# A recommender tower on eight cores: six tables looked up instead of five, two tiles of rows instead of three, pair dots, and VectorE work in quarter pieces

## The chip, the cores and the metric

The program runs on the 8 cores of one Trainium2 chip. Each core takes 256 of the 2048 samples; no core talks to another, but all read from the same memory at once. The metric is the device time in microseconds (us) of the slowest core. Of the kernel before there are 3 runs: median 116.03 us, 115.81 to 116.91.

## What is computed

For each sample, 32 embedding rows of 256 numbers are fetched from 32 tables (1000, 1250 or 12500 rows each), all 496 dot products of two different rows are taken, 16 dense features are appended, and three layers follow. Everything is float32.

```python
    e = jnp.stack([tbl_0[ids[:, 0]], tbl_1[ids[:, 1]], ... tbl_31[ids[:, 31]]], axis=1)
    dots = jnp.einsum('bnd,bmd->bnm', e, e)
    z = dots[:, iu, ju]                       # 496 pairs i < j
    h = jnp.concatenate([z, dense_ctx], axis=1)
    h = jnp.maximum(h @ W_top1 + b_top1, 0.0)     # 512 -> 512
    h = jnp.maximum(h @ W_top2 + b_top2, 0.0)     # 512 -> 256
    y = h @ W_top3                                # 256 -> 1
```

## The kernel before

**Two ways to fetch.** Five of the tables of 1000 rows (`LOOKED`) are read whole into `stage`, one megabyte each, and looked up with TensorE: ScalarE rounds half a table (a chunk) to its leading part (`part_hi`), VectorE makes the rest (`part_lo`, L536) and a one-hot matrix of the ids (`onehot`, L549), and TensorE multiplies (`look_up`, L398, 16 matmuls of 256 columns a chunk, two chunks a table). ScalarE stores the result into `XT`. The other 27 tables are joined into one, and GpSimd fetches their rows with 54 indirect DMAs of 128 rows each (L357), with a memset of `pace` before each one that spaces them out. Two gathers make a unit; TensorE turns a unit with four transposes (`turn_unit`, L378), and VectorE or ScalarE copies it to `XT`, feature by feature beside each other: `XT` is [depth, half, sample, feature].

**Dots.** When all looked-up tables are stored, TensorE takes the dot products (`dots`, L416): four samples (a quad, 4 x 32 = 128 columns) at once, `XT` as weights against itself, two matmuls of 128x128 a quad. Only the four 32x32 blocks on the diagonal are wanted. Four quads make a group, which VectorE and ScalarE copy to `Z` (L524, and L651 through `copy`), two blocks each.

**Tiles.** The rows are handled in three tiles of 128, 64 and 64 samples. When a tile's quads are done, VectorE transposes `Z` to `T` (`turn_z`, L565, with the predicated and diagonal copies L575 and L582), TensorE turns four blocks (`turn_c`, L433), ScalarE and VectorE copy these to `TT`, and TensorE runs the layers (L442, L454, L463) with ReLUs between. A tile of 64 has 64 moving columns in the layers; its number of matmuls is the same as that of a tile of 128.

**What sets the order.** One loop over the steps (one per unit) is written out on each engine. A step on TensorE is: the lookups of `LOOK_AT` (two chunks in each of the first five steps), the turn of the unit, then as many quads as are complete, then one stage of a tile (`TILE_AT`): turn, layer 1 in two halves, layer 2, layer 3. The last tile runs after the last dots, with nothing beside it.

SyncE's queue issues in program order: ids, the ids to look up (`ids_all`, broadcast to all partitions), the tables, then the dense features and the weights. Three stage buffers exist, so table n waits until table n-3 has been split (`load_table`, L313).

Of the kernel before, what the change touches and what calls it, by code (L numbers as in the profile page):

```python
# [25 lines left out]
ROWS = 2 * P  # L26

LOOKED = (1, 6, 18, 23, 24)
# [27 lines left out]
QUADS = ROWS // QUAD  # L56
TILE_QUADS = (Q, Q // 2, Q // 2)
TILES = len(TILE_QUADS)
TILE_END = tuple(sum(TILE_QUADS[:t + 1]) for t in range(TILES))
GROUP = 4  # L60
GROUPS = QUADS // GROUP
GROUPS_END = tuple(end // GROUP for end in TILE_END)
assert TILE_END[-1] == QUADS


def tile_of(q):
    return next(t for t in range(TILES) if q < TILE_END[t])


def first_of(t):  # L70
    return TILE_END[t] - TILE_QUADS[t]


def columns_of(t):
    return QUAD * TILE_QUADS[t]

# [32 lines left out]
def groups_until(step):  # L109
# [3 lines left out]

DONE_AT = tuple(next(step for step in range(UNITS) if quads_until(step) >= TILE_END[t]) for t in range(TILES - 1))
STAGES = ((None, None, "turn", "layer1a", "layer1b", "layer2", "layer3"),
          (None, "turn", "layer1a", "layer1b", "layer2", "layer3"))
TILE_AT = {DONE_AT[t] + k: (t, what) for t in range(TILES - 1) for k, what in enumerate(STAGES[t])}
assert len(TILE_AT) == sum(len(stages) for stages in STAGES) and max(TILE_AT) < UNITS
# [3 lines left out]
def by_dve(u):  # L122

    if u <= DOTS_FROM:

        return u in (DOTS_FROM - 2, DOTS_FROM)
    if any(done < u <= done + 2 for done in DONE_AT):

        return u == LAST_UNIT - 1
    return u % 2 == 0 and u != LAST_UNIT  # L130
# [26 lines left out]
def row_places():  # L157

    return [(tile_of(q), Q * j + q - first_of(tile_of(q))) for q in range(QUADS) for j in range(QUAD)]


def y_index():

    return [QUAD * first_of(t) + lane // Q * TILE_QUADS[t] + lane % Q for t, lane in row_places()]

# [23 lines left out]
def build(nc, ids, ids_looked, joined, tables, dense, w1, b1, w2, b2, w3, y):  # L189
# [5 lines left out]
    with ExitStack() as ctx:  # L195
# [26 lines left out]
        Z_first = sb("Z_first", [P, N_FEAT, Q])  # L222

        Z_late = stage[STAGE_RING - 1][:, 0:N_FEAT * Q // DEPTH, :].rearrange("p r (m q) -> p (r m) q", q=Q)
        Z = (Z_first, Z_first, Z_late)
# [5 lines left out]
        y_sb = sb("y_sb", [1, ROWS])  # L231
# [21 lines left out]
        turn_banks = [banks[0:3], banks[0:3], [xt_ps[0][:, :, :].rearrange("p h (k b) -> p (h k) b", b=P),  # L253
# [52 lines left out]
        def _(sp):  # L306
# [26 lines left out]
            sp.dma_start(y, y_sb[:, :]).then_inc(y_stored, 16)  # L333
# [28 lines left out]
        def _(pe):  # L362
# [42 lines left out]
            def dots(first, end):  # L405
                for q in range(first, end):
# [29 lines left out]
            def layer1(t, m, blocks):  # L436
                for k in blocks:
# [4 lines left out]
                    last = pe.matmul(banks[m][:, m, 0:columns_of(t)], w1_sb[:, k, m * P:(m + 1) * P], TT[:, k, 0:columns_of(t)],  # L442
# [4 lines left out]
            def layer2(t):  # L447
                for k in range(M1):
# [4 lines left out]
                    for m in range(M2):  # L453
                        last = pe.matmul(banks[H2_BANK[m]][:, m, 0:columns_of(t)], w2_sb[:, k, m * P:(m + 1) * P],  # L454
                                         h1[:, k, 0:columns_of(t)],
# [4 lines left out]
            def layer3(t):  # L460
                for k in range(M2):
                    pe.wait_ge((h2_by_act, h2_by_dve)[k], t + 1)
                    last = pe.matmul(banks[Y_BANK][0:1, 3, 0:columns_of(t)], w3_sb[:, k:k + 1], h2[:, k, 0:columns_of(t)],  # L463
# [5 lines left out]
            for step in range(UNITS):  # L469
# [7 lines left out]
                t, what = TILE_AT.get(step, (0, None))  # L477
                if what == "turn":
                    turn_c(t, EARLY_BLOCKS + LATE_BLOCKS)
                if what == "layer1a" and t == 0:  # L480
# [5 lines left out]
                if what == "layer2":  # L486
                    layer2(t)
# [296 lines left out]
```

## Time and profile before

| | before |
|---|---|
| median of 3 runs | 116.03 us |
| the profiled execution's own time | 115.87 us |
| its span (slowest core, core 7) | 114.1 us |
| spans of the 8 cores | 112.0 to 114.1 us |
| TensorE matmul / weight load busy | 82% / 79% |
| VectorE, ScalarE, GpSimd busy | 48%, 39%, 69% |
| DMA: bytes, mean | 14.64 MB, 128 GB/s |

The span is from the first to the last instruction; the time is 1.8 us more than the span. Names such as L416 are lines of the kernel. In the trace each float32 matmul of the program is two passes, each with a weight load of its own (the 128 matmuls of the dots are 256 entries); the lookup's matmuls, in a rounded type, are one pass each. A ScalarE copy has the line of a helper, L651, so its tile tells which copy it is. Spans of cores other than the slowest can be asked from the same execution.

### The profile page before, as it was taken

What the parts mean: (1) busy time and instruction counts of PE and PEld (TensorE: products, weight loads), DVE (VectorE), ACT (ScalarE), POOL (GpSimd) and SP (SyncE); (2) the same over time, 40 slices, a digit from 0 to 9 for tenths busy, and PEclk for the clock granted to TensorE, in tenths of its full rate; (3) what the DMA queues carried; (4) which work ended last, traced back from release to release, by engine and by line L of the source; (5) the groups of instructions that cost most, each with busy time, mean ns of one, the idle gap of its engine ahead of it and who ended that gap; (6) DMA issues with size and microseconds to landing.
All of it is one profiled execution on the core that took longest, in us unless ns stands there. A gap on an engine that the chain in (4) does not pass through costs nothing.

```text
span 114.1 us, 1954 instructions; the slowest of 8 cores (112.0 to 114.1 us)
## 1 busy us (share of the span) xinstructions
PE 93.9 (82%) x728; PEld 89.8 (79%) x728; DVE 54.6 (48%) x119; ACT 44.9 (39%) x120; POOL 78.7 (69%) x116
## 2 busy tenths in 40 slices
PE   4950199059994699989999999999999699977992
PEld 4950198059783699989999999899989599966991
DVE  0044290059492696724745468833345724045410
ACT  4000510092740908335455555841527614252121
POOL 4889898889989898988888888888888883000000
PEclk9997559967999557999999999999999999999999
DMA  1899999999999999422233223332233223000000
GB/s 48 158 256 193 220 229 235 228 220 241 201 237 230 214 297 354 153 82 75 85 95 92 63 75 98 92 88 68 80 92 92 69 75 92 0 0 0 6 0 0
DMA packets 4669, 14.64 MB, mean 128 GB/s; under 512 B 1794, under 2 KB 1795, under 8 KB 3907
## 3 DMA queue, kind: packets, MB, share of 16 engines
q1 hardware_dynamic: 2068, 7.43, 28.0%
q0 software_dynamic: 2592, 7.08, 23.3%
q8 instruction: 6, 0.10, 0.4%
q14 instruction: 3, 0.02, 0.1%
HBM read 14.51 MB, written 0.00 MB: 127 GB/s over the span
## 4 chain that ended last, share of the span: by engine, by line
PE 68%; DMA 16%; issue 4%; ACT 4%; SPq 3%; DVE 3%
PE dots_ps L416 24%; PE bank L398 18%; DMA stage<-tbl 16%; PE xt_ps L378 9%; PE bank L442 9%; PE bank L454 4%; SPq L313 2%; DVE T L565 2%; ACT XT L651 2%; SPq L317 1%; PE bank L463 1%; PE bank L433 1%; ACT part_hi L651 1%; ACT stage L651 1%; PE xt_ps L433 0%
## 5 line engine op out<-in xcount | busy, mean ns | idle before, releaser
L357 POOL DMA_INDIRECT X<-joined,rows_sb x54 | 57.5, 1065 | 15.4 <-POOL pace L355 14.4
L416 PE MATMUL dots_ps<-XT 128*128 128x128 f32 x256 | 32.9, 276 | 1.0 <-DVE XT L514 0.6
L416 PEld LDWEIGHTS dots_ps<-XT 128*128 128x128 f32 x256 | 30.5, 192 | 1.7 <-DVE XT L514 0.8
L398 PE MATMUL bank<-onehot,part_hi 125*128 125x256 f32 x80 | 15.0, 344 | 13.7 <-ACT part_hi L651 10.8
L398 PEld LDWEIGHTS bank<-onehot,part_hi 125*128 125x128 f32 x80 | 13.3, 245 | 14.7 <-issue 14.5
L651 ACT ACTIVATE part_hi<-stage 125x1024 fp32r<-125x1024 f32 x10 | 10.0, 1051 | 29.2 <-DMA stage<-tbl 29.2
L355 POOL MEMSET pace<- 128x320 f32 x53 | 20.1, 379 | 0.1
L536 DVE TENSOR_TENSOR part_lo<-stage,part_hi 125x1024 fp32r<-125x1024 f32 x10 | 12.1, 1222 | 16.4 <-ACT part_hi L651 15.4
L378 PE MATMUL xt_ps<-ident,X 128*128 128x128 f32 x108 | 16.3, 274 | 0.0
L651 ACT ACTIVATE XT<-xt_ps 128x432 f32<-128x432 f32 (+21 forms) x49 | 11.9, 318 | 7.5 <-PE xt_ps L378 6.4
L549 DVE TENSOR_TENSOR onehot<-ids_all,row_of 125x1024 fp32r<-125x1024 int32 x10 | 12.1, 1218 | 4.6 <-DMA ids_all<-ids_looked 4.6
L524 DVE COPY Z_first<-dots_ps 32x128 f32<-32x128 f32 x24 | 9.0, 374 | 10.3 <-PE dots_ps L416 7.1
L398 PE MATMUL bank<-onehot,part_lo 125*128 125x256 f32 x80 | 13.8, 325 | 0.0
L398 PEld LDWEIGHTS bank<-onehot,part_lo 125*128 125x128 f32 x80 | 12.9, 238 | 0.4 <-DVE part_lo L536 0.2
L378 PEld LDWEIGHTS xt_ps<-ident,X 128*128 128x128 f32 x108 | 12.6, 142 | 0.3 <-issue 0.2
L651 ACT ACTIVATE Z_first<-dots_ps 32x128 f32<-32x128 f32 x24 | 9.3, 388 | 8.2 <-PE dots_ps L416 4.3
L442 PE MATMUL bank<-TT,w_sb 128*128 128x64 f32 (+1 forms) x96 | 11.6, 274 | 0.1
L442 PEld LDWEIGHTS bank<-TT,w_sb 128*128 128x128 f32 x96 | 11.2, 192 | 0.2 <-ACT TT L651 0.2
L508 DVE COPY XT<-xt_ps 128x486 f32<-128x486 f32 (+12 forms) x30 | 8.2, 328 | 4.3 <-PE xt_ps L378 2.9
L385 PE MATMUL bank<-ident 128*128 128x128 f32 x36 | 6.8, 368 | 1.7 <-POOL ident L342 1.7
L385 PEld LDWEIGHTS bank<-ident 128*128 128x128 f32 x36 | 6.4, 198 | 1.7 <-POOL ident L342 1.7
L651 ACT ACTIVATE XT<-bank 128x256 f32<-128x256 f32 x10 | 5.4, 638 | 2.0 <-PE bank L398 2.0
(39 smaller groups left out, 42.6 us busy)
## 6 DMA issues: line engine op xcount, KB each, us to landing
stage<-tbl SPq DMA_DIRECT2D x5, 896.0 KB
w_sb<-w SPq DMA_DIRECT2D x1, 1024.0 KB
X<-joined,rows_sb POOLq DMA_INDIRECT x54, 11.6
stage<-tbl SPq DMA_DIRECT2D x5, 104.0 KB
w_sb<-w SPq DMA_DIRECT2D x1, 512.0 KB
ids_all<-ids_looked SPq DMA_DIRECT2D x1, 384.0 KB, 13.7
ids_all<-ids_looked SPq DMA_DIRECT2D x1, 256.0 KB, 6.1
ids_sb<-ids SPq DMA_DIRECT2D x1, 54.0 KB, 1.7
```

The source lines that it names most:

```text
L355: pool.memset(pace[:, :], 0.0).then_inc(paced, 1)
L357: pool.indirect_dma_start(X[:, g % X_RING, :], None, joined, bass.IndirectOffsetOnAxis(rows_sb[:, g:g + 1], 0)).then_inc(gathered[g], 16)
L378: last = pe.transpose(turned_rows(u, h)[:, e * P:(e + 1) * P], X[:, g % X_RING, h * P:(h + 1) * P], ident[:, :])
L385: pe.transpose(banks[WARM_BANK][:, 0, :], ident[:, :], ident[:, :])
L398: last = pe.matmul(look_ps[n % 2][h], part[q % PART_RING][0:TABLE_P, r, h * P:(h + 1) * P], onehot[q % ONEHOT_RING][0:TABLE_P, r, :], star ...
L416: last = pe.matmul(dots_ps[g % 2][:, place, :], rows, rows, start=(h == 0), stop=(h == HALVES - 1))
L442: last = pe.matmul(banks[m][:, m, 0:columns_of(t)], w1_sb[:, k, m * P:(m + 1) * P], TT[:, k, 0:columns_of(t)], start=(k == EARLY_BLOCKS[0] ...
L508: done = engine_copy(XT[:, :, row:row + rows, slot:slot + slots], xt_ps[u % 2][:, :, at:at + rows * slots].rearrange("p h (b f) -> p h b f ...
L524: done = engine_copy(Z[t][own, :, first:first + GROUP].rearrange("p m q -> p q m"), dots_ps[g % 2][own, :, own])
L536: dve.tensor_tensor(part_lo[q % PART_RING][0:TABLE_P], chunk_of(q), part_hi[q % PART_RING][0:TABLE_P].bitcast(F32), ALU.subtract).then_inc ...
L549: dve.tensor_tensor(onehot[q % ONEHOT_RING][0:TABLE_P, :, :], each.broadcast_to(shape), rows.broadcast_to(shape), ALU.is_equal).then_inc(o ...
L651: return act.activation(dst, src, ACT.Copy)
```

## The change

- `LOOKED` has six tables instead of five (feature 25 is added), so there are 26 joined tables, 52 gathers, 26 units and 12 chunks; the dots start with step 5 instead of step 4. `ids_all` grows from 5 to 6 rows of ids, and its second load from 3 to 4.
- Two tiles of 128 rows instead of 128, 64 and 64. The special buffer for the last tile, its memset and the strided copies go away.
- A quad's dots are taken in two pairs of samples: four matmuls of 64x64 instead of two of 128x128, the second pair's output on partitions 64 to 127.
- `make_lo` and `make_onehot` issue four instructions of 256 elements for each one of 1024.

```diff
-LOOKED = (1, 6, 18, 23, 24)
+TILES = 2
+ROWS = TILES * P
+
+LOOKED = (1, 6, 18, 23, 24, 25)
...
-TILE_QUADS = (Q, Q // 2, Q // 2)
...
+QUADS = TILES * Q
 GROUP = 4
+PAIR = 2 * N_FEAT
...
-STAGES = ((None, None, "turn", "layer1a", "layer1b", "layer2", "layer3"),
-          (None, "turn", "layer1a", "layer1b", "layer2", "layer3"))
...
+STAGES = (None, None, "turn", "layer1a", "layer1b", "layer2", "layer3")
+FIRST_TILE_AT = {FIRST_DONE + k: what for k, what in enumerate(STAGES)}
...
                     for h in range(HALVES):
-                        rows = XT[:, h, QUAD * q:QUAD * (q + 1), :].rearrange("p b f -> p (b f)")
-                        last = pe.matmul(dots_ps[g % 2][:, place, :], rows, rows,
-                                         start=(h == 0), stop=(h == HALVES - 1))
+                        for p in range(QUAD // 2):
+                            rows = XT[:, h, QUAD * q + 2 * p:QUAD * q + 2 * (p + 1), :].rearrange("p b f -> p (b f)")
+                            last = pe.matmul(dots_ps[g % 2][PAIR * p:PAIR * (p + 1), place, 0:PAIR], rows, rows,
+                                             start=(h == 0), stop=(h == HALVES - 1))
...
-                last = pe.matmul(banks[m][:, m, 0:columns_of(t)], w1_sb[:, k, m * P:(m + 1) * P], TT[:, k, 0:columns_of(t)],
+                last = pe.matmul(banks[m][:, m, :], w1_sb[:, k, m * P:(m + 1) * P], TT[:, k, :],
...
-                dve.tensor_tensor(part_lo[q % PART_RING][0:TABLE_P], chunk_of(q),
-                                  part_hi[q % PART_RING][0:TABLE_P].bitcast(F32), ALU.subtract).then_inc(lo_ready, 1)
+                for r in range(CHUNK_TILES):
+                    done = dve.tensor_tensor(part_lo[q % PART_RING][0:TABLE_P, r, :], chunk_of(q)[:, r, :],
+                                             part_hi[q % PART_RING][0:TABLE_P, r, :].bitcast(F32), ALU.subtract)
+                done.then_inc(lo_ready, 1)
...
-                dve.tensor_tensor(onehot[q % ONEHOT_RING][0:TABLE_P, :, :], each.broadcast_to(shape), rows.broadcast_to(shape),
-                                  ALU.is_equal).then_inc(onehot_ready, 1)
+                for r in range(CHUNK_TILES):
+                    place = CHUNK_TILES * c + r
+                    row = row_of[0:TABLE_P, place:place + 1].broadcast_to([TABLE_P, ROWS])
+                    done = dve.tensor_tensor(onehot[q % ONEHOT_RING][0:TABLE_P, r, :], ids_all[0:TABLE_P, n, :], row, ALU.is_equal)
+                done.then_inc(onehot_ready, 1)
```

On TensorE, where the last table's lookups meet the first dots, the kernel before has this (counts are matmuls of the program; `part_hi4` is ring buffer 4):

```order
L398 MATMUL bank0<-onehot0,part_hi3 128x256 x4
L398 MATMUL bank1<-onehot0,part_hi3 128x256 x4
L398 MATMUL bank0<-onehot0,part_lo3 128x256 x4
L398 MATMUL bank1<-onehot0,part_lo3 128x256 x4
L398 MATMUL bank0<-onehot1,part_hi4 128x256 x4
L398 MATMUL bank1<-onehot1,part_hi4 128x256 x4
L398 MATMUL bank0<-onehot1,part_lo4 128x256 x4
L398 MATMUL bank1<-onehot1,part_lo4 128x256 x4
L378 MATMUL xt_ps0<-ident,X 128x128 x4
L416 MATMUL dots_ps0<-XT 128x128 x8
L416 MATMUL dots_ps1<-XT 128x128 x2
```

and the changed kernel this:

```order
L353 MATMUL xt_ps0<-ident,X 128x128 x4
L373 MATMUL bank2<-onehot2,part_hi0 128x256 x4
L373 MATMUL bank3<-onehot2,part_hi0 128x256 x4
L373 MATMUL bank2<-onehot2,part_lo0 128x256 x4
L373 MATMUL bank3<-onehot2,part_lo0 128x256 x4
L373 MATMUL bank2<-onehot3,part_hi1 128x256 x4
L373 MATMUL bank3<-onehot3,part_hi1 128x256 x4
L373 MATMUL bank2<-onehot3,part_lo1 128x256 x4
L373 MATMUL bank3<-onehot3,part_lo1 128x256 x4
L353 MATMUL xt_ps1<-ident,X 128x128 x4
L392 MATMUL dots_ps0<-XT 64x64 x16
L392 MATMUL dots_ps1<-XT 64x64 x4
```

The 32 lookups of one more table and one more turn now stand ahead of the first dots, and the first five quads are 20 small matmuls instead of 10.

Late in TensorE's program, the second of the three tiles stands between the dots before:

```order
L433 MATMUL bank<-ident,T 128x128 x4
L378 MATMUL xt_ps<-ident,X 128x128 x4
L416 MATMUL dots_ps<-XT 128x128 x4
L442 MATMUL bank<-TT,w_sb 128x64 x8
L378 MATMUL xt_ps<-ident,X 128x128 x4
L416 MATMUL dots_ps<-XT 128x128 x4
L442 MATMUL bank<-TT,w_sb 128x64 x8
L378 MATMUL xt_ps<-ident,X 128x128 x4
L416 MATMUL dots_ps<-XT 128x128 x6
L454 MATMUL bank<-h,w_sb 128x64 x8
L416 MATMUL dots_ps<-XT 128x128 x4
L463 MATMUL bank<-h,w_sb 1x64 x2
```

and in the changed kernel the same end of the program is

```order
L392 MATMUL dots_ps<-XT 64x64 x12
L353 MATMUL xt_ps<-ident,X 128x128 x4
L392 MATMUL dots_ps<-XT 64x64 x8
L353 MATMUL xt_ps<-ident,X 128x128 x4
L392 MATMUL dots_ps<-XT 64x64 x20
L353 MATMUL xt_ps<-ident,X 128x128 x4
L392 MATMUL dots_ps<-XT 64x64 x12
L360 MATMUL bank<-ident 128x128 x8
```

The turn and the three layers of the middle tile are gone; what is left alternates between 64x64 dots and 128x128 transposes. Over the whole program there are 21 such blocks of dots.

On VectorE the program began with

```order
L549 TENSOR_TENSOR onehot1<-ids_all,row_of 125x1024
L536 TENSOR_TENSOR part_lo0<-stage0,part_hi0 125x1024
L536 TENSOR_TENSOR part_lo1<-stage0,part_hi1 125x1024
L549 TENSOR_TENSOR onehot2<-ids_all,row_of 125x1024
L536 TENSOR_TENSOR part_lo2<-stage1,part_hi2 125x1024
```

and now it has

```order
L520 TENSOR_TENSOR onehot1<-ids_all,row_of 125x256 x4
L506 TENSOR_TENSOR part_lo0<-stage0,part_hi0 125x256 x4
L506 TENSOR_TENSOR part_lo1<-stage0,part_hi1 125x256 x4
L520 TENSOR_TENSOR onehot2<-ids_all,row_of 125x256 x4
L506 TENSOR_TENSOR part_lo2<-stage1,part_hi2 125x256 x4
```

in the same order, four instructions for one.

## Rows read from the trace of the kernel before

**Rows 1.** Spans and granted TensorE clock by core: the slowest

```profile
core 7: 114.1 us, clock 0.925
```

**Rows 2.** The page's chain that ended last, shares of the span

```profile
PE dots_ps L416 24%; PE bank L398 18%; DMA stage<-tbl 16%; PE xt_ps L378 9%; PE bank L442 9%; PE bank L454 4%; SPq L313 2%; DVE T L565 2%; ACT XT L651 2%; SPq L317 1%; PE bank L463 1%; PE bank L433 1%; ACT part_hi L651 1%; ACT stage L651 1%; PE xt_ps L433 0%
```

**Rows 3.** Core 7, ScalarE's timeline: start, length, work, [idle before]

```profile
22.93 2.01 ACT L651 ACTIVATE part_hi<-stage 125x1024 fp32r<-125x1024 f32 x2 [8.34 <-DMA stage<-tbl]
...
36.88 2.01 ACT L651 ACTIVATE part_hi<-stage 125x1024 fp32r<-125x1024 f32 x2 [4.29 <-DMA stage<-tbl]
...
43.22 2.01 ACT L651 ACTIVATE part_hi<-stage 125x1024 fp32r<-125x1024 f32 x2 [3.36 <-DMA stage<-tbl]
```

**Rows 4.** Core 7, the chain in order of time: start, length, what

```profile
49.91 2.47 PE dots_ps L416 x20
52.38 0.44 PE xt_ps L378 x4
52.82 2.23 PE dots_ps L416 x20
...
74.95 1.79 PE bank L442 x16
...
84.75 0.53 PE bank L463 x4
...
91.43 1.73 PE bank L442 x16
...
100.70 0.31 PE bank L463 x4
...
102.23 1.59 PE dots_ps L416 x12
```

**Rows 5.** Core 5, ScalarE's timeline: the last table's arrival

```profile
41.14 2.01 ACT L651 ACTIVATE part_hi<-stage 125x1024 fp32r<-125x1024 f32 x2 [2.46 <-DMA stage<-tbl]
```

**Rows 6.** Core 5, VectorE's timeline behind that arrival

```profile
42.23 1.22 DVE L536 TENSOR_TENSOR part_lo<-stage,part_hi 125x1024 fp32r<-125x1024 f32 x1
43.37 1.22 DVE L549 TENSOR_TENSOR onehot<-ids_all,row_of 125x1024 fp32r<-125x1024 int32 x1
44.51 1.22 DVE L536 TENSOR_TENSOR part_lo<-stage,part_hi 125x1024 fp32r<-125x1024 f32 x1
```

**Rows 7.** Core 5, TensorE's timeline: the first dots

```profile
47.78 1.47 PE L416 MATMUL dots_ps<-XT 128*128 128x128 f32 x11 [0.35 <-ACT XT L651]
```

**Rows 8.** Groups of instructions, shapes apart: count, busy, mean ns, idle before

```profile
L565 DVE STREAM_TRANSPOSE T<-Z_first 128x256 f32<-128x256 f32 x4 | 1.5, 424 | 0.6 <-issue 0.4
```

**Rows 9.** DMA issues of the page: queue, count, KB each, us to landing

```profile
stage<-tbl SPq DMA_DIRECT2D x5, 896.0 KB
...
stage<-tbl SPq DMA_DIRECT2D x5, 104.0 KB
...
ids_all<-ids_looked SPq DMA_DIRECT2D x1, 384.0 KB, 13.7
```

**Rows 10.** Core 7, TensorE's timeline: the middle tile's turn

```profile
88.37 0.38 PE L433 MATMUL bank<-ident,T 128*128 128x128 f32 x2
89.67 0.44 PE L433 MATMUL bank<-ident,T 128*128 128x128 f32 x2 [0.92 <-DVE T L582]
```

**Rows 11.** Core 7, TensorE's timeline of 100.2 to 101.0 us

```profile
99.98 0.72 PE L416 MATMUL dots_ps<-XT 128*128 128x128 f32 x5
100.63 0.38 PE L463 MATMUL bank<-h,w_sb 128*1 128x64 f32 x4
100.95 0.33 PE L378 MATMUL xt_ps<-ident,X 128*128 128x128 f32 x1
```

**Rows 12.** Core 7, GpSimd's timeline: the last two gathers

```profile
92.54 0.95 POOL L357 DMA_INDIRECT X<-joined,rows_sb  x1 [0.27 <-POOL pace L355]
...
94.14 0.95 POOL L357 DMA_INDIRECT X<-joined,rows_sb  x1 [0.27 <-POOL pace L355]
```

**Rows 13.** DMA issues of 84 to 97 us: KB left out, median us to landing

```profile
X<-joined,rows_sb POOLq DMA_INDIRECT x7, 2.8
```

More of the change, by code:

```diff
@@ L55 @@
 Q = P // QUAD
-QUADS = ROWS // QUAD
-TILE_QUADS = (Q, Q // 2, Q // 2)
-TILES = len(TILE_QUADS)
-TILE_END = tuple(sum(TILE_QUADS[:t + 1]) for t in range(TILES))
+QUADS = TILES * Q
 GROUP = 4
+PAIR = 2 * N_FEAT
 GROUPS = QUADS // GROUP
[L62 to L75, printed above, removed]
+TILE_GROUPS = Q // GROUP
 K_TILES = 4
@@ L110, in groups_until @@
     return quads_until(step) // GROUP
-DONE_AT = tuple(next(step for step in range(UNITS) if quads_until(step) >= TILE_END[t]) for t in range(TILES - 1))
-STAGES = ((None, None, "turn", "layer1a", "layer1b", "layer2", "layer3"),
-          (None, "turn", "layer1a", "layer1b", "layer2", "layer3"))
-TILE_AT = {DONE_AT[t] + k: (t, what) for t in range(TILES - 1) for k, what in enumerate(STAGES[t])}
-assert len(TILE_AT) == sum(len(stages) for stages in STAGES) and max(TILE_AT) < UNITS
+FIRST_DONE = next(step for step in range(UNITS) if quads_until(step) >= Q)
+STAGES = (None, None, "turn", "layer1a", "layer1b", "layer2", "layer3")
+FIRST_TILE_AT = {FIRST_DONE + k: what for k, what in enumerate(STAGES)}
 LAYER1_PARTS = {"layer1a": (0, 1), "layer1b": (2, 3)}
@@ L126, in by_dve @@
         return u in (DOTS_FROM - 2, DOTS_FROM)
-    if any(done < u <= done + 2 for done in DONE_AT):
-        return u == LAST_UNIT - 1
+    if FIRST_DONE < u <= FIRST_DONE + 2:
+        return False
     return u % 2 == 0 and u != LAST_UNIT
@@ L157, in row_places @@
 def row_places():
-    return [(tile_of(q), Q * j + q - first_of(tile_of(q))) for q in range(QUADS) for j in range(QUAD)]
-def y_index():
-    return [QUAD * first_of(t) + lane // Q * TILE_QUADS[t] + lane % Q for t, lane in row_places()]
+    return [(q // Q, Q * j + q % Q) for q in range(QUADS) for j in range(QUAD)]
 def operand_rows():
@@ L564, in turn_z @@
                 for columns in T_COLUMNS:
-                    dve.transpose(T[:, :, columns, :].rearrange("p c m i -> p m c i"), Z[t][:, columns, :]).then_inc(z_turned, 1)
+                    dve.transpose(T[:, :, columns, :].rearrange("p c m i -> p m c i"), Z[:, columns, :]).then_inc(z_turned, 1)
                 if t == 0:
@@ L706, in _ @@
                     group_dots(g)
-                t, what = TILE_AT.get(step, (0, None))
+                what = FIRST_TILE_AT.get(step)
                 if what == "turn":
-                    operand(t)
-                if what == "layer1a" and t == 0:
+                    operand(0)
+                if what == "layer1a":
                     act.wait_ge(small_landed, 48)
@@ L713, in _ @@
                     if m % 2 == 0:
[L714 removed]
+                        relu1(0, m)
                 if what == "layer2":
[L716 removed]
+                    relu2(0)
                 if what == "layer3":
[L718 removed]
+                    out(0)
             act.wait_ge(turned, UNITS)
@@ L782 @@
     y = np.stack([r["y"][0] for r in result.results])
-    return y[:, y_index()].reshape(-1, 1)
+    return y[:, tile * P + lane].reshape(-1, 1)
```

84 lines of the change are left out of this document (33 added, 51 removed).

## The prediction

> **What bounds the kernel now.** I read the spans by core first: the slowest is core 7, 114.1 us [rows 1]. The profiled execution took 115.87 us, 1.8 us more than that span; the median of the three runs is 116.03. Sums below are made against 114.1 and 115.87. About 1% is what a measurement of this kernel can tell from no change.
>
> The chain of work that ended last is TensorE's for two thirds, with DMA at 16%, all of that for tables [rows 2]. In order of time it has three stretches.
>
> - *Tables.* ScalarE sits idle until each table lands, at 36.88 and 43.22 us for the last two, and at 22.93 for the second; the three gaps from the second to the fifth average 6.8 us and the last is 6.3 [rows 3]. First dots on core 7: 49.91 [rows 4], 6.69 us behind the last table. On core 5 the same stretch is 41.14 to 47.78, 6.64 us [rows 5, 7]. There, VectorE's pieces start 1.14 us apart, back to back [rows 6]: the last lookups go at VectorE's pace.
> - *Dots, turns, two tiles of layers.* TensorE works from 49.91 to 103.82, 53.9 us [rows 4]. The reader is to see 20 passes of dots in 2.23 us, 0.1115 each, and a turn in 0.44.
> - *The tail,* from 103.82 to 114.1: 10.3 us, the last tile with nothing beside it.
>
> **Part 1, a sixth table.** The new table is 1,000 KB in the queue behind the fifth [rows 9]. Its load waits for the third table to be split, long before its turn comes, so the queue stays full and the gap to it is that of its neighbours: I take 6.0 us, a little under 6.3, since the weights that share the end of this traffic now come later. Bounds: 4 (the 6.3 less a third, should the traffic thin out as other cores finish) and 6.8. The ids to look up grow from 384 to 512 KB ahead of the second table: 128 of 1,000 KB times 6.3 is 0.8 us, on every later table. Last table on core 7: 43.2 + 6.0 + 0.8 = 50.0.
>
> The 32 further lookup passes cost nothing beyond this: those of the fifth table run while the sixth arrives. That needs TensorE done with one table in one gap; if it is at the lower clock there (the mean over the run is 0.925, [rows 1]), it starts late, as part of the range.
>
> **Part 2, quarter pieces on VectorE.** No row shows a 256-element piece of these two lines. The nearest is the 128x256 transpose, 0.424 us [rows 8], against 1.22 for 1024 elements. A 1024 piece starts 1.14 after the one before, so 0.08 is overlapped; a 256 piece then takes 0.34, four of them 1.36 instead of 1.14. Bounds: 1.14 (all the overhead hidden) and 1.70 (none overlapped). Behind the last table stand three such groups before the last lookups can run (`part_lo`, `onehot`, `part_lo`, [rows 6]): +0.66 us. For earlier tables four groups are 5.4 us, inside a gap of 6. So the first dots are at 50.0 + 6.65 + 0.66 = 57.3, against 49.9: **+7.4**.
>
> **Part 3, two gathers and one unit fewer.** Behind the first dots TensorE turns 20 units instead of 22: 2 x 0.44 = **-0.9**. The gathers end 2 x 1.60 us earlier [rows 12], which nobody waits for, since the dots start later.
>
> **Part 4, the middle tile goes.** From 88.37 to 89.67 and one more pair of turns (0.22), 1.5 us, with VectorE's 0.92 wait in it [rows 10]. Its layers: three blocks of 16 passes at 1.73 and the four passes of L463 in 0.31 [rows 4], with 0.2 for the switch around it (part 5) 5.7 in all. Together **-7.2**. It ran beside nothing but copies, all cover. The tile that replaces the last one has 128 columns: a block of 16 passes is 1.79 instead of 1.73, three of them in the tail, +0.18; L463 0.53 instead of 0.31, +0.22; the copies and ReLUs have 64 more elements at some 1.04 ns (from 1.22 and 0.424 for 1024 and 256), three on the path, +0.2. **+0.6** in the tail.
>
> **Part 5, dots in pairs.** 256 passes of 128 columns become 512 of 64. What does a pass of 64 moving columns and 64 weight columns cost? Moving side: L463 has one weight column, and 128 moving columns cost 0.53 for four passes, 64 cost 0.31: 0.055 us less a pass for 64 columns less. Weight side: with 128 weight columns a pass of 64 moving columns still costs 1.73/16 = 0.108, so loading 128 columns sets it, and 64 should load in 0.054. Both say 0.055, and half of 0.1115 is 0.056: **0** for all 512. Bounds: 0.028 (two pairs side by side) and 0.083 (one 64-column load exposed in every second pass).
>
> But the switch of shape costs something. Around L463: five dots start at 99.98, so L463 should start at 100.54, and starts at 100.63, +0.09. Its four passes should be done in 0.22 and the next transposes start 0.32 later, +0.10 [rows 11]. Some 0.2 for going in and out of narrow weights; with the first load exposed on the way back (half of 0.108) 0.25. There are 21 blocks of 64x64 dots between 128x128 work: 21 x 0.25 = **+5.3**. Bounds: 0 (64 wide is no switch) and 0.35 each. The Trainium skill, "TensorEngine Tiling (Array Packing)", Key Properties, says that changing the tiling mode drains TensorE, while changing the tile does not. The trace agrees with the first half in these 0.2 us.
>
> **Sum.** 114.1 + 7.4 - 0.9 - 7.2 + 0.6 + 5.3 = 119.3 span; with 1.8 outside it 121.1, and 0.16 for the median over the profiled execution: **121.3 us**, 4.5% more.
>
> **Rivals.**
>
> - *The two pairs run side by side* (faster). Outputs on different partitions could let the second pair's pass start with the first's. Then 512 passes cost 14.3 instead of 28.5. Against it: the loads, at 0.054 each, already fill the time, if only one runs at a time; the rows show no two loads at once. The path on TensorE would be 57.3 + 53.9 - 0.9 - 7.2 + 5.3 - 14.3 = 94.1. The last gather is issued 3.2 earlier than 94.14 and lands 2.8 later [rows 12, 13], 93.7, or some 95 if the longer table traffic slows a few. Then from the last turn (100.95 before, [rows 11]) to the end 13.2 + 0.6: 108.8 span, 110.6 us. It decides as soon as a pass is under about 0.044 us: 512 x 0.011 takes back 5.3. The skill's same page, Theoretical Speedup and Key Properties, speaks for it: up to twice the speed for 64 columns, tiles loading and multiplying independently. 12%.
> - *No switch cost for 64 columns.* Then 121.3 - 5.3 = 116.0, no change. For it: L463 is one column wide, not 64, and is the only row. 13%.
> - *Pair passes are dearer:* each change of pair exposes a load of 0.054: 64 quads x 4 changes, 256 x 0.054 = +13.8, 135 us; with half of each exposed 128. For it: after L463 the 128-column load was seen exposed. 18%.
> - *The sixth table lands sooner or later than its neighbours:* 119 to 122; inside my forecast.
>
> **How the numbers follow.** The forecast (tables late by 7, switches paid, passes at half price) has 57%, with a range of its own of 118 to 125. The rival without switch cost pulls the low end to 115.5, the dear passes the high end to 128; the fast rival (12%) and the dearest cases (8%) stay outside. Faster by over 1%: the first rival, and a little of the second with an early table, 0.14. Within 1%: most of the second, 0.09. Slower: 0.77.
>
> **What would show it.** The sixth `part_hi` at 50 us on the slowest core, 6.8 behind where the fifth was (less: the table price is wrong). First dots at 57. VectorE's 256-element pieces 0.34 apart. A block of 40 dot passes in 2.25 us and the transposes behind it another 0.1 later; a block well under 2 means side by side, over 3 means exposed loads. No gather waited for. From the end of the dots to the end 10.9. The prediction is wrong if the dots' stretch is not near 51 us.

## The result and the profile after

The changed kernel takes 124.97 us (median of 10 runs, 123.82 to 126.6), the kernel before 116.48 in the same comparison (10 runs, 115.81 to 118.19): ratio 1.069, 95% interval 1.065 to 1.074. It was forecast at 121.3 (115.5 to 128), slower. Medians and ranges, here and below, are of all executions, while a ratio compares the fast ones alone, so it can differ from the quotient of the medians. The profiled execution took 124.67 us, its slowest core, core 5, has a span of 122.9.

The first thing to see is that the cores are no longer alike. Before they lay within 112.0 and 114.1; in the spans by core of the changed kernel there are 15 us between the fastest and the slowest, and both are on one die (cores 0 to 3 have 111.8 to 117.4):

```profile
core 5: 122.9 us, clock 0.903
core 6: 107.3 us, clock 0.952
```

**The tables.** Core 5's timeline of ScalarE, the last two tables' arrival and the first copies of dots (answers to [rows 3, 5]):

```profile
40.73 2.01 ACT L619 ACTIVATE part_hi<-stage 125x1024 fp32r<-125x1024 f32 x2 [2.65 <-DMA stage<-tbl]
...
47.27 2.01 ACT L619 ACTIVATE part_hi<-stage 125x1024 fp32r<-125x1024 f32 x2 [3.56 <-DMA stage<-tbl]
...
56.07 0.79 ACT L619 ACTIVATE Z<-dots_ps 32x128 f32<-32x128 f32 x2 [1.70 <-PE dots_ps L392]
60.82 0.77 ACT L619 ACTIVATE Z<-dots_ps 32x128 f32<-32x128 f32 x2 [3.96 <-remote]
```

Behind the sixth table stand these groups on VectorE (answers to [rows 6]):

```profile
48.36 1.43 DVE L506 TENSOR_TENSOR part_lo<-stage,part_hi 125x256 fp32r<-125x256 f32 x4 [0.35 <-ACT part_hi L619]
49.70 1.42 DVE L520 TENSOR_TENSOR onehot<-ids_all,row_of 125x256 fp32r<-125x256 int32 x4
51.05 1.42 DVE L506 TENSOR_TENSOR part_lo<-stage,part_hi 125x256 fp32r<-125x256 f32 x4
```

**The dots.** TensorE on core 3 (answers to [rows 4, 7]): 40 small passes take from 55.10 to 56.42, where the transposes begin, 0.033 us each, and 16 take 0.61.

```profile
55.10 1.39 PE L392 MATMUL dots_ps<-XT 128*64 128x64 f32 x40 [0.34 <-ACT XT L619]
56.42 0.66 PE L353 MATMUL xt_ps<-ident,X 128*128 128x128 f32 x4
57.01 1.39 PE L392 MATMUL dots_ps<-XT 128*64 128x64 f32 x40
...
63.92 0.69 PE L392 MATMUL dots_ps<-XT 128*64 128x64 f32 x16
64.53 0.66 PE L353 MATMUL xt_ps<-ident,X 128*128 128x128 f32 x4
```

The same stretch on core 5, the slowest, is broken up. Every seven passes or so TensorE stands for 0.2 to 0.5 us, for nothing that the profile can name ("issue"):

```profile
54.51 1.39 PE L392 MATMUL dots_ps<-XT 128*64 128x64 f32 x40 [0.34 <-ACT XT L619]
55.83 0.66 PE L353 MATMUL xt_ps<-ident,X 128*128 128x128 f32 x4
56.42 1.60 PE L392 MATMUL dots_ps<-XT 128*64 128x64 f32 x33
58.39 0.36 PE L392 MATMUL dots_ps<-XT 128*64 128x64 f32 x5 [0.37 <-issue]
59.17 0.29 PE L392 MATMUL dots_ps<-XT 128*64 128x64 f32 x2 [0.42 <-issue]
...
72.11 1.19 PE L392 MATMUL dots_ps<-XT 128*64 128x64 f32 x16 [0.71 <-ACT XT L619]
```

There is a second sign. The second group of dots is complete with the 24th pass of the block at 56.42, at 0.030 each (worked out below) that is about 57.2, but ScalarE copies it at 60.82, over 3 us later, and the idle time ahead of it is put down to "remote", a releaser that the trace can't place. On core 3 the same group is complete at about 57.7, and its copy stands at 57.97:

```profile
57.97 0.79 ACT L619 ACTIVATE Z<-dots_ps 32x128 f32<-32x128 f32 x2 [0.89 <-PE dots_ps L392]
```

So on core 5 either TensorE runs behind its own records, or the word that its passes are done comes late; the trace does not part the two. I call this the lag. From the first dots to the end of the last ones core 5 needs 54.51 to 112.03, 57.5 us; cores 0 to 2, without a lag, need 47.0 to 47.8. Core 6 needs only 52.70 to 96.47, 43.8, though its copies too are up to 2.0 us late: a small lag alone does not set the span. The row at 72.11 shows one more part of it: 16 passes in 1.12 us instead of 0.61. The granted clock is 0.50 from 73.2 to 82 us (the lower of the two levels, 1.2 of 2.4 GHz), after TensorE had been standing between its passes since 58.

**The gathers.** On core 3 TensorE waits for them, which it was forecast never to do (waits of TensorE: us, times, longest):

```profile
PE xt_ps L353 <- DMA X<-joined,rows_sb: 7.5, 11, 1.3
```

Part of this was there before: in the kernel before TensorE waits 2.5 to 2.8 us for gathers on each of the cores 0 to 3, and on core 7, from which the forecast was read, not at all. The waits on core 3 have a second price: behind two of them, 0.42 and 1.33 us at 89 to 91 us, the granted clock is 0.50 from 92 to 104 us, and 16 small passes take 1.06 us there.

Core 7's GpSimd shows where they lose their time; before, no gather on any core took over 2.0 us:

```profile
43.37 2.70 POOL L332 DMA_INDIRECT X<-joined,rows_sb  x1 [0.27 <-POOL pace L330]
...
46.72 5.44 POOL L332 DMA_INDIRECT X<-joined,rows_sb  x1 [0.27 <-POOL pace L330]
...
52.81 0.95 POOL L332 DMA_INDIRECT X<-joined,rows_sb  x1 [0.27 <-POOL pace L330]
```

and VectorE beside it:

```profile
45.89 1.42 DVE L520 TENSOR_TENSOR onehot<-ids_all,row_of 125x256 fp32r<-125x256 int32 x4
...
48.57 1.42 DVE L520 TENSOR_TENSOR onehot<-ids_all,row_of 125x256 fp32r<-125x256 int32 x4
49.91 1.42 DVE L506 TENSOR_TENSOR part_lo<-stage,part_hi 125x256 fp32r<-125x256 f32 x4
53.08 0.82 DVE L483 COPY XT<-xt_ps 128x40 f32<-128x40 f32 x3 [1.74 <-PE xt_ps L353]
```

VectorE's four groups from 45.89 on end at 51.3; the gather ends at 52.16, 0.8 later, a little less than a gather takes by itself (0.95). It looks as if it had hardly begun before.

### The profile page after: what moved, and what is told of

Same layout as the page of the kernel before. It is cut to its first block, busy times and chain, and to the rows that moved or that the text cites. A ratio compares the mean times of both kernels' runs of the same rounds, so it can differ in the third digit from the quotient of the medians.

```text
span 122.9 us, 2463 instructions; the slowest of 8 cores (107.3 to 122.9 us)
## 1 busy us (share of the span) xinstructions
PE 93.1 (76%) x956; PEld 79.6 (65%) x956; DVE 61.4 (50%) x185; ACT 44.8 (36%) x111; POOL 78.1 (64%) x112
## 4 chain that ended last, share of the span: by engine, by line
PE 29%; DMA 29%; another core or an unknown queue 15%; ACT 10%; DVE 10%; SPq 4%; issue 2%
DMA stage<-tbl 29%; PE dots_ps L392 10%; PE bank L418 7%; PE xt_ps L353 6%; ACT XT L619 4%; ACT Z L619 4%; DVE part_lo L506 3%; PE bank L430 3%; SPq L288 3%; DVE onehot L520 2%; DVE XT L483 2%; ACT part_hi L619 2%; PE bank L373 2%; SPq L292 1%
## 5 line engine op out<-in xcount | busy, mean ns | idle before, releaser
L332 POOL DMA_INDIRECT X<-joined,rows_sb x52 | 57.7, 1109 | 14.8 <-POOL pace L330 7.6
L392 PE MATMUL dots_ps<-XT 128*64 128x64 f32 x512 | 26.1, 246 | 11.0 <-issue 4.7
L392 PEld LDWEIGHTS dots_ps<-XT 128*64 128x64 f32 x512 | 21.3, 154 | 17.4 <-issue 13.4
L506 DVE TENSOR_TENSOR part_lo<-stage,part_hi 125x256 fp32r<-125x256 f32 x48 | 17.1, 417 | 11.1 <-ACT part_hi L619 11.1
L619 ACT ACTIVATE Z<-dots_ps 32x128 f32<-32x128 f32 x32 | 12.3, 384 | 26.7 <-remote 18.7
L498 DVE COPY Z<-dots_ps 32x128 f32<-32x128 f32 x32 | 11.8, 369 | 18.8 <-remote 15.1
L520 DVE TENSOR_TENSOR onehot<-ids_all,row_of 125x256 fp32r<-125x256 int32 x48 | 17.0, 413 | 4.9 <-DMA ids_all<-ids_looked 4.9
L483 DVE COPY XT<-xt_ps 128x468 f32<-128x468 f32 (+13 forms) x32 | 8.9, 333 | 12.2 <-PE xt_ps L353 5.4
L619 ACT ACTIVATE XT<-xt_ps 128x468 f32<-128x468 f32 (+15 forms) x42 | 10.4, 325 | 5.7 <-remote 4.3
L418 PE MATMUL bank<-TT,w_sb 128*128 128x128 f32 x64 | 8.5, 286 | 0.1
L418 PEld LDWEIGHTS bank<-TT,w_sb 128*128 128x128 f32 x64 | 7.8, 196 | 0.5 <-ACT TT L619 0.3
```

The lines of the kernel that those rows point to most:

```text
L332: pool.indirect_dma_start(X[:, g % X_RING, :], None, joined, bass.IndirectOffsetOnAxis(rows_sb[:, g:g + 1], 0)).then_inc(gathered[g], 16)
L392: last = pe.matmul(dots_ps[g % 2][PAIR * p:PAIR * (p + 1), place, 0:PAIR], rows, rows, start=(h == 0), stop=(h == HALVES - 1))
L418: last = pe.matmul(banks[m][:, m, :], w1_sb[:, k, m * P:(m + 1) * P], TT[:, k, :], start=(k == EARLY_BLOCKS[0]), stop=(k == LATE_BLOCKS[-1]))
L483: done = engine_copy(XT[:, :, row:row + rows, slot:slot + slots], xt_ps[u % 2][:, :, at:at + rows * slots].rearrange("p h (b f) -> p h b f ...
L498: done = engine_copy(Z[lanes, :, first:first + GROUP].rearrange("p m q -> p q m"), dots_ps[g % 2][lanes, :, own])
L506: done = dve.tensor_tensor(part_lo[q % PART_RING][0:TABLE_P, r, :], chunk_of(q)[:, r, :], part_hi[q % PART_RING][0:TABLE_P, r, :].bitcast( ...
```

## The experiments

**First: which part costs what.** The changed kernel with the dots of before:

```diff
-for p in range(QUAD // 2):
-    rows = XT[:, h, QUAD * q + 2 * p:QUAD * q + 2 * (p + 1), :]...
-    pe.matmul(dots_ps[g % 2][PAIR * p:PAIR * (p + 1), place, 0:PAIR], rows, rows, ...)
+rows = XT[:, h, QUAD * q:QUAD * (q + 1), :]...
+pe.matmul(dots_ps[g % 2][:, place, :], rows, rows, ...)
```

> The changed kernel with the dots taken back to two 128x128 matmuls a quad; six tables, two tiles and quarter pieces stay. Theory H (hidden slowness of the pair passes): in the changed kernel VectorE and ScalarE get a group of dots 0.27 us behind its last pass on cores 0 to 3, but up to 3.9 us behind on core 5, so TensorE is really further behind than its recorded starts say; with 128x128 passes this lag is 0.31 on every core again and the time falls to 112 to 115 us, ratio 0.97 to 0.99 to the kernel before (first dots 4.6 later, one unit and the middle tile less: 114.1 + 4.6 - 0.9 - 7.2 + 0.6 = 111.2 span). Theory T (the sixth table and the quarter pieces are what costs, as my sum had it at +7.4): the pairs matter little and it stays at 119 us or more.

Measured: 120.74 us (117.78 to 126.44, 4 runs), before beside it 116.38, ratio 1.015 (1.001 to 1.029; it rests on the executions of 117.78 and 119.33). The lag is gone from all cores, and the result still isn't the 112 to 115 that I expected. The executions differ by over 8 us. In the profiled one, of 122.15 us, core 4 is slowest, at 120.4 us, with a gather that takes 8.74 us:

```profile
31.31 8.74 POOL L332 DMA_INDIRECT X<-joined,rows_sb  x1 [0.27 <-POOL pace L330]
...
44.77 5.44 POOL L332 DMA_INDIRECT X<-joined,rows_sb  x1 [0.27 <-POOL pace L330]
```

VectorE beside it works without a break from before 31.31 until the row at 37.78 ends; only there is a start 1.40 behind the last one and not 1.34, a hole of 0.06 us, and the gather ends 0.9 behind that hole:

```profile
37.78 1.44 DVE L519 TENSOR_TENSOR onehot<-ids_all,row_of 125x256 fp32r<-125x256 int32 x4
39.18 1.43 DVE L505 TENSOR_TENSOR part_lo<-stage,part_hi 125x256 fp32r<-125x256 f32 x4
```

The kernel before with the pair dots alone (the same edit the other way round):

> The kernel before with the dots alone in pairs, 64x64. Theory H: one or more cores of 4 to 7 show copies of a group of dots over 1 us behind the last pass, core 5 the most, and the time is 119 to 125 us, ratio 1.03 to 1.07. Theory T, or pairs that run side by side without a price: 109 to 116 us, ratio 0.94 to 1.00. As predicted (passes at half price, 0.25 us for each of 22 blocks): 121 us.

Measured: 129.1 us (126.72 to 137.0, 5 runs) against 116.38, ratio 1.090 (1.077 to 1.104; it rests on the executions of 126.72 and 127.95). The pairs are the larger cost, more by themselves than in the changed kernel (1.069 against 1.015). On this chip the lag was on cores 0 to 3; core 3 had 127.3 us, core 7 111.5.

**Is it the data?** The changed kernel with the operands of the dots taken from a tile of zeros (`rows = fixed[:, p, :]`), so that all dots are 0 and the work is the same:

> The changed kernel with the same 64x64 matmuls, but both operands read from a small tile of zeros instead of XT, so the dots are not computed; shapes, waits and order are as they were. If the hidden slowness comes from what the array does with the numbers (a limit that depends on the data), the lag of core 5 falls from over 3 us to about 0.27 and the slowest core comes down to 108 to 115 us. If it comes from issue, from instruction loading or from the shape alone, nothing changes: 122 to 126 us.

Measured: 123.59 us (121.42 to 125.05, 4 runs), ratio 1.058 (1.043 to 1.073), on the same chip and with the lag on its cores 0 to 3 again, up to 3.2 us. What is multiplied does not matter.

**What is left without pairs and pieces.** The kernel before with two tiles of 128 rows and nothing else:

```diff
-TILE_QUADS = (Q, Q // 2, Q // 2)
+TILES = 2
```

> The kernel before with two tiles of 128 rows and nothing else of the change: five tables, quads, VectorE pieces of 1024. My sum has -7.2 for the middle tile and +0.6 in the tail: 107.5 span if TensorE alone sets it. But the gathers are not fewer: on cores 0 to 3 the last one is issued at 95 us and lands 2.8 later, and 13.8 us follow from the last turn, 111.6. So 111 to 114 us in time, ratio 0.96 to 0.98. If the middle tile filled waits for gathers anyway: ratio 0.99 to 1.00.

Measured: 114.62 us (113.72 to 115.22, 4 runs), ratio 0.981 (0.971 to 0.991), as expected. TensorE now waits for gathers on all eight cores, 2.2 us (core 1) to 6.8 us (core 0, the PE line of its waits):

```profile
PE xt_ps L353 <- DMA X<-joined,rows_sb: 6.8, 8, 1.2
```

And the changed kernel without pairs and without quarter pieces, which has the sixth table besides:

```diff
-for r in range(CHUNK_TILES):
-    done = dve.tensor_tensor(part_lo[...][0:TABLE_P, r, :], chunk_of(q)[:, r, :], ...)
-done.then_inc(lo_ready, 1)
+dve.tensor_tensor(part_lo[...][0:TABLE_P], chunk_of(q), ...).then_inc(lo_ready, 1)
```

> The changed kernel with 128x128 dots and with single VectorE instructions: what is left of the change is the sixth table and the two tiles. With five tables the same stood at 0.981. First dots at 51.5 to 54 us instead of 46 to 50, gathers of at most 2 us, two gathers fewer (last issue near 91 to 93). If the gathers bound the five-table version and not the first dots, the sixth table costs little: span 111 to 114, ratio 0.975 to 1.00. Rival, the table's full price on the path (+5): 119, ratio 1.02 to 1.03.

Measured: 113.81 us (113.15 to 114.67, 6 runs) against 116.13, ratio 0.983 (0.975 to 0.992). Set against the 0.981 with five tables (on another chip), the sixth table costs nothing that can be seen, though the first dots come at 51.9 to 56.5 us. The gathers do not set the end here: five of the eight cores never wait for one, the others 0.3 to 1.0 us. The slowest core is the one with the latest first dots, core 6, 112.9 us:

```profile
56.48 2.47 PE L391 MATMUL dots_ps<-XT 128*128 128x128 f32 x20 [0.34 <-ACT XT L616]
```

So the table does delay the end, but with five tables TensorE spent time of that order on waits for gathers; the sixth puts one in place of the other. Against the run with the quarter pieces (1.015), these cost about 3% in this place, and nearer 6% by the medians of all executions.

**Quarter pieces alone.** The kernel before with `make_lo` and `make_onehot` in four instructions:

> The kernel before with only the quarter pieces on VectorE (part_lo and onehot in four instructions each). My theory: a train of such pieces keeps GpSimd's gather instructions from finishing, so single gathers take up to 4 to 5.5 us instead of 2.0 at most, the last gather is issued at 98 to 104 us instead of 94 to 96, and the time is 118 to 121 us, ratio 1.02 to 1.045. Rival: the pieces cost only their own overhead behind the last table, 0.7 us; then the gathers look as before and the ratio is 1.00 to 1.01.

Measured: 117.51 us (116.41 to 120.21, 4 runs) against 116.13; a ratio can rest on two of them alone, 116.41 and 117.25, against 116.11, 1.006 without an interval. That is the rival's 1.00 to 1.01, not my theory's 118 to 121 us. Yet the mechanism is there, a gather of core 3 being

```profile
32.16 4.05 POOL L357 DMA_INDIRECT X<-joined,rows_sb  x1 [0.27 <-POOL pace L355]
```

but the last gathers are issued at 92.8 to 95.8 us, as before (93.7 to 95.8), not at 98 to 104. I had overlooked that the whole 1024-element instructions already slow gathers, to 1.62 us each, only more of them. With five tables the two come to the same sum (56 to 59 us of gathers a core either way); with six and quarter pieces the sum is 55 to 68. That the longer trains behind the last table make this difference, as in the rows above, is argued and not tested.

**Pairs without quarter pieces.** The changed kernel with whole instructions on VectorE:

> The changed kernel with single VectorE instructions of 1024 elements again, pairs kept. My theory: gathers take at most 2 us and nobody waits for them on the undisturbed cores, whose spans fall from 112 to 117 to 107 to 110; on the die where TensorE falls behind its recorded starts the slowest core stays near 119 to 122, so the time is 119 to 123, ratio 1.03 to 1.05. Rival: if the lag has to do with VectorE's or GpSimd's trains, it goes and the time is 109 to 112.

Measured: 122.49 us (120.28 to 125.87, 4 runs) against 116.13; a ratio can rest on 120.28 and 121.45 alone, against 116.11, 1.04 without an interval. As my theory had it, the cores without a lag fall to 108.7 to 110.3, and the other die keeps it (108.8 to 118.5):

```profile
core 2: 108.7 us, clock 0.921
...
core 5: 118.5 us, clock 0.914
```

**Side by side, or the rate?** The pair passes of a quad can run two at a time, on two halves of the output partitions. Here they may not; from the third group on both go to the same half (the other half of these groups' dots is left out), in the kernel before:

```diff
-for h in range(HALVES):
-    for p in range(QUAD // 2):
-        ... dots_ps[g % 2][PAIR * p:PAIR * (p + 1), place, 0:PAIR]
+for p in range(QUAD // 2):
+    for h in range(HALVES):
+        ... dots_ps[g % 2][0:PAIR, place, PAIR * p:PAIR * (p + 1)]
```

> The kernel before with 64x64 pair dots, but from the third group on both pairs of a quad go to the same 64 output partitions, one pair after the other (the output is wrong: half of Z is left stale; all other work is the same). It has as many passes as the pairs in the kernel before that came out at 1.09, but no two may run side by side. My theory A: TensorE falls behind its recorded starts because two column tiles are fed side by side. Then a pass costs 0.055 us, a block of 20 quads 2.2 us or so, the copies to Z start 0.3 us behind the last pass of a group on every core, and the time is before plus about 21 switches of 0.28, less nothing: 119 to 123 us, ratio 1.02 to 1.06. Rival B: it is the rate of recorded passes or loads, whichever tile they go to. Then, at 18 passes a us where before had 9 and the side-by-side pairs 33, the copies are late on one die again, by 0.5 to 2 us, and the time is 124 to 130.

Measured: 131.14 us (130.34 to 131.56, 5 runs), ratio 1.130 (1.116 to 1.144). My theory A fell. The lag is there, on core 5 as in the changed kernel (ScalarE's timeline; span 129.5 against 115.9 of core 3):

```profile
59.38 0.78 ACT L654 ACTIVATE Z_first<-dots_ps 32x128 f32<-32x128 f32 x2 [2.48 <-remote]
...
63.38 0.77 ACT L654 ACTIVATE Z_first<-dots_ps 32x128 f32<-32x128 f32 x2 [0.89 <-remote]
```

These are the third and the fourth group, whose last passes the trace has at 56.49 and 59.89.

It is not the two halves. What is left of my two theories is how many small passes come in a time; then 17 a us is enough. The run gave something else: the price of a small pass by itself. On core 3, without a lag, 24 passes take 1.54 us and 16 take 1.07, so one is 0.059:

```profile
61.38 1.61 PE L419 MATMUL dots_ps<-XT 128*64 128x64 f32 x24
62.93 0.66 PE L379 MATMUL xt_ps<-ident,X 128*128 128x128 f32 x4
63.51 1.15 PE L419 MATMUL dots_ps<-XT 128*64 128x64 f32 x16
64.59 0.66 PE L379 MATMUL xt_ps<-ident,X 128*128 128x128 f32 x4
```

**Does it need the gathers?** On every core of these runs the lag ended at about the time of the last gathers. So the gathers from the 29th on were left out, all else being that of the run without quarter pieces:

```diff
+if g >= X_RING:
+    pool.memset(spare[:, :], 0.0).then_inc(gathered[g], 16)
+    continue
```

> The changed kernel with single VectorE instructions, and with the gathers from the 29th on left out (the buffers keep the rows of earlier ones, so the output is wrong; turns, dots and layers are all there). The one-tile run showed that TensorE falls behind whichever tile the pair passes go to, so side by side is not the cause; the lag ended on each core at about the time of its last gathers. Theory A: the lag needs both, the dense stream of small TensorE instructions and the gathers' traffic. Then the copies to Z start 0.27 us behind the last pass on every core, no core has stalls in its dots, and the slowest span is 105 to 110 us, ratio 0.92 to 0.96. Rival B: the rate alone does it. Then one die shows copies late by 1 to 3 us still, and the slowest core stays at 116 to 120, ratio 1.02 to 1.05.

Measured: 106.4 us (105.41 to 107.98, 4 runs), ratio 0.916 (0.913 to 0.920), a little below the 0.92 to 0.96 of theory A. TensorE has the same dots at the same pace, and once the last gathers are out, at 52 to 56 us, the lag is gone: on core 5 no idle time ahead of the copies is "remote" any more, where the run of pairs without quarter pieces, which differs from this one in the late gathers alone (and ran on another chip), has 14.9 us of it. These are the groups of ScalarE's copies on core 5, of that run

```profile
L617 ACT ACTIVATE Z<-dots_ps 32x128 f32<-32x128 f32 x32 | 12.3, 383 | 21.1 <-remote 14.9 <-PE dots_ps L392 5.7
```

and of this one:

```profile
L621 ACT ACTIVATE Z<-dots_ps 32x128 f32<-32x128 f32 x32 | 12.4, 386 | 10.9 <-PE dots_ps L396 10.6
```

Two cores of one die (4 and 6) still had copies up to 1.9 us late in the two or three groups while their last gathers ran, and none after. At this spacing of the gathers it takes both: the stream of small instructions on TensorE, and the gathers.

**The other side of the same thing.** If it takes both, more gathers a us should do it without pairs. I did not see that when I chose this run; it was meant as a faster kernel. Two tiles, dots of 128x128, and a shorter memset ahead of the later gathers:

```diff
-pool.memset(pace[:, :], 0.0).then_inc(paced, 1)
+pool.memset(pace[:, 0:(PACE if g < X_RING else 32)], 0.0).then_inc(paced, 1)
```

> The kernel before with two tiles of 128 rows (0.981 by itself), and with the memset ahead of each gather from the 29th on cut from 320 to 32 elements. My theory: that kernel ends by its gathers, each 1.60 us behind the last; with some 1.3 us each the last is issued at about 86 to 88 us and TensorE is what ends last: 49.9 + 53.9 - 7.2 + 10.9 = 107.5, span 107 to 110, ratio 0.93 to 0.96. Rival: the gathers' own pace is set behind the memset (queue or memory), and closer issues take longer each: then no gain, ratio 0.975 to 0.99.

Measured: 136.87 us (133.64 to 138.09, 6 runs) against 116.28. In all six executions cores 0 to 3 take 104.2 to 108.0 us and cores 4 to 7 130.2 to 136.4. Two of the spans of the profiled one:

```profile
core 3: 105.7 us, clock 0.952
core 4: 134.2 us, clock 0.835
```

One die does better than expected (107 to 110), the other has the largest lag of all. On core 4 the gathers follow each other by 1.36 us instead of 1.60 and are all issued by 88.4, but TensorE, with its 128x128 dots, stops for up to 9 us, and a group that it shows done at about 73.5 is copied at 90.28, when the gathers are over (TensorE, then ScalarE, then GpSimd of core 4). Core 4's lower clock, 0.835, does not explain this, since the 9.08 us are a wait:

```profile
73.59 0.70 PE L353 MATMUL xt_ps<-ident,X 128*128 128x128 f32 x4
83.37 2.08 PE L391 MATMUL dots_ps<-XT 128*128 128x128 f32 x8 [9.08 <-DVE XT L482]
```

```profile
90.28 0.76 ACT L616 ACTIVATE Z<-dots_ps 32x128 f32<-32x128 f32 x2 [16.30 <-remote]
```

```profile
87.04 0.95 POOL L332 DMA_INDIRECT X<-joined,rows_sb  x1 [0.27 <-POOL pace L330]
88.40 0.95 POOL L332 DMA_INDIRECT X<-joined,rows_sb  x1 [0.27 <-POOL pace L330]
```

So the memset ahead of each gather, which looks like waste, keeps the kernel before out of this; where between 1.36 and 1.60 us of spacing the border lies was not tried. With pairs in the last four of the 16 groups besides:

> The same as two_tiles_fast_pace with pairs for the last four of the sixteen groups of dots, which are taken when the gathers are over or nearly. 128 passes at 0.030 instead of 64 at 0.1115 save 3.3 us, some 6 switches of 0.28 give back 1.7. My theory (TensorE falls behind only where small passes and gathers meet): no lag in these groups, 1 to 2 us less than two_tiles_fast_pace. Rival: a lag there too, then 1 us more or worse.

Measured: 134.5 us (132.2 to 137.45, 6 runs), with the one die at 103.5 to 104.9 us and the other at 128.3 to 131.3. The 1 to 2 us of my theory are there between the undisturbed dies; the time is that of the other.

**A version that beats both.** Pairs only where the last gathers are being issued: the changed kernel with whole VectorE instructions, quads in groups 1 to 14 and pairs in the last two (`if g >= PAIRS_FROM`, which is 14 counted from 0):

> The changed kernel with single VectorE instructions and with pairs for the last two of the sixteen groups only; the other dots are 128x128. Without these pairs it stood at 0.983. The last 32 passes of 128 columns (20 and 12, 3.6 us on the path) become 64 small ones at 0.030, 1.9 us, and three switches of 0.28 come on. Theory: no lag, as the last gathers are being issued at 92 us, so 0.5 to 1.2 us less: ratio 0.970 to 0.982, copies to Z 0.3 us behind the last pass on all cores. Rival: the small passes bring a lag at once wherever the last gathers still run; then copies up to 1 us late in group 15 on one die, and 0.985 to 1.00.

Measured: 113.15 us (111.52 to 114.19, 6 runs) against 116.62 (12 runs), ratio 0.969 (0.962 to 0.975), a shade better than expected. In the profiled execution all eight cores lie within 108.7 and 109.8 us, and nothing lags. Against the version without pairs (0.983, 0.975 to 0.992, on another chip) the gain is small, as the two intervals meet. Core 1's TensorE shows the 40 and 24 small passes on the path, and that the last turn now waits for its gather:

```profile
93.88 1.67 PE L394 MATMUL dots_ps<-XT 128*64 128x64 f32 x40
95.48 0.44 PE L354 MATMUL xt_ps<-ident,X 128*128 128x128 f32 x2
96.94 0.44 PE L354 MATMUL xt_ps<-ident,X 128*128 128x128 f32 x2 [1.03 <-DMA X<-joined,rows_sb]
98.01 0.92 PE L394 MATMUL dots_ps<-XT 128*64 128x64 f32 x24 [0.63 <-DVE XT L495]
```

## Why the prediction was right or wrong, step by step

The time lies in the range and on the forecast side, 3.7 us above the forecast, but the sum got there by errors that cancel, so the closeness is luck. On core 5 the start was 2.8 us too late in the sum (57.3 against 54.5), the stretch of the dots 6.4 too short (51.1 against 57.5), the tail right (10.9). And 51.1 was itself a wrong price with two costs left out: with passes at the 0.030 us and switches at the 0.28 us that the runs show, the same sum gives 38.6, and where nothing lags and no late gather comes, in the run without them, six cores measure 38.0.

- **Part 1, the sixth table, +6.8: near in size, laid on the wrong core.** Over the eight cores the last table landed at 40.6 us on average before and at 46.4 after, 5.8 later; the gap from the fifth to the sixth is 6.5 on core 5 (40.73 to 47.27). But "Last table on core 7: 43.2 + 6.0 + 0.8 = 50.0" took core 7's late place for a fixed one. In the changed kernel no core has its last table after 47.4, and core 7 has it at 45.5. So the first dots on the slowest core are at 54.5 instead of 57.3. And the delay had less to bear on: without pairs and pieces the later start cost nothing in the time (0.983 against 0.981), as it took the place of waits for gathers of 2.2 to 6.8 us.
- **Part 2, quarter pieces, +0.66: the price on VectorE was right, the cover was wrong.** Forecast 1.36 from one group of four to the next, measured 1.34; from the last table to the first dots 7.2 us on core 5, forecast 7.3. What the step left out is GpSimd. The step that failed is in part 3, that the gathers end earlier, "which nobody waits for, since the dots start later": single gathers take up to 5.44 us beside these trains, and core 3 waits 7.5 us for gathers. It was read from core 7 alone. The two runs with 128x128 dots put this at 0.983 to 1.015. The Trainium skill, "SBUF — State Buffer", section "SBUF: two separate sides", says that VectorE, when an instruction has two inputs in the SBUF, and GpSimd, when it reads there, exclude each other for the whole of an instruction. The gathers that end 0.8 to 0.9 us behind VectorE's trains agree with that; that GpSimd gets no turn between one short instruction and the next is what the rows add.
- **Parts 3 and 4, the unit and the middle tile, -0.9, -7.2 and +0.6: right in themselves, but with five tables most of it not on the path.** In the run with six tables and neither pairs nor pieces, core 6 never waits for a gather, and from its first dots to the end of the last ones it needs 45.5 us; the sum has 53.9 - 0.9 - 7.2 = 45.8. The tail of core 5 in the changed kernel is 112.03 to 122.9, 10.9 us, as forecast. Two tiles alone brought 2% (0.981), 2.2 us by the ratio, since with less work on TensorE it waits for the gathers.
- **Part 5, the pairs at "0 for all 512": failed for the kernel, held for a pass by itself.** The forecast was 0.055 to 0.056 us a pass; on one half of the partitions it is 0.059. Side by side, as the changed kernel has them, it is 0.61 against 1.32 us for 16 and 40 passes, 0.030, close to the bound of 0.028. That the loads "already fill the time, if only one runs at a time" was the error: the passes come as fast as only two at a time can. The first rival, at 12%, had the mechanism. The Trainium skill, "TensorEngine Tiling (Array Packing)", Key Properties, cited there, says that tiles work independently, and these rows agree (0.030 against 0.059). The rival's span of 108.8 us is what cores without a lag and without quarter pieces have (108.7 to 110.3).
- **The switches, 0.25 each: right.** A turn behind small passes takes 0.59 instead of 0.44 (55.83 to 56.42), and a block has 0.13 over its passes (1.32 - 40 x 0.030 = 0.12; 0.61 - 16 x 0.030 = 0.13): 0.28. The rival without switch cost falls.
- **What no case had: the lag.** It costs core 5 its place: 57.5 us of dots and turns, where cores 0 to 2 of the same execution, without a lag, need 47.0 to 47.8. The third rival (dear passes, exposed loads) gives a similar time, and is wrong in its mechanism: on one die the small passes are cheap throughout, and with the late gathers left out they are cheap everywhere. I had the test for the dots' stretch ("not near 51 us"): it was 57.5 on the slowest core and 43.8 on the fastest, near 51 on neither (core 3 has 51.4, with 7.5 us of waits for gathers in it). By that test the prediction's account of this stretch is wrong, though its time is in the range.

## What to carry to other kernels

An engine's cheaper instructions can make a kernel slower through what they share with others: before cutting an instruction on VectorE into short ones, look at what GpSimd does in the same stretch, and before raising TensorE's rate of instructions, at how densely gathers are issued beside it (with the reserve on recording at the end of this document). Look at the spans of all cores and at the wait "remote" before pricing a change from the slowest core, and try a denser form only where the gathers are over: here pairs in the last two groups went with a ratio of 0.969 instead of 0.983, and pairs everywhere cost the kernel before 9%. A delay put there on purpose (the memset ahead of each gather) should be tested for what it protects before it is counted as a gain.

## What the runs showed of the hardware that I had not expected

- Two 64x64 float32 passes to different halves of the output partitions run side by side: 0.030 us a pass, against 0.059 for passes to one half and 0.1115 for 128x128.
- A train of 256-element VectorE instructions (each has two inputs; one input was not tried) holds a gather on GpSimd for as long as it has no hole: 2.70, 5.44 and 8.74 us, against 0.95 alone and 1.62 beside 1024-element instructions. Once a hole of 0.06 us was enough to let it through.
- One die, the same one in all kept traces of a chip, shows TensorE behind its records where small passes (17 or 33 a us) meet gathers 1.60 us apart, or 128x128 passes (9 a us) meet gathers 1.36 us apart: by up to 3.9 us in the first case and 16.8 in the second. The other die shows nothing of it. It is there with dots of zeros, and with both pairs on one half.
- The die that lags is, in every run, the one on whose cores the trace has no landing time for the gathers. These are the gathers of 56 to 84 us in the changed kernel, on core 0 and then on core 5:

```profile
X<-joined,rows_sb POOLq DMA_INDIRECT x18, 2.8
```

```profile
X<-joined,rows_sb POOLq DMA_INDIRECT x18
```

The same holds for the kernel before, which doesn't lag (in two runs of one chip, without pairs, one or two cores of that die still have the time). So landing events are lost on that die already, and TensorE's stops may come from the same crowded path. Whether that path is one that the program needs, or only the recording of events, which each instruction and each landing feeds, stays open: all runs here are recorded ones, and no experiment could take that away.
